# The place of the norm's last step in ScalarE's order, in a pipelined attention stage

## What was changed

The norm's last step of tile t-2 now stands in turn t, behind the copy of the turned probabilities of tile t-1. Before, the step of tile t-1 stood in turn t, behind the exponentials of tile t+1. The last tile's step is done behind the loop.

```diff
@@ -730,6 +730,8 @@
                 for t in TURNS:
                     if real(t - 1):
                         keep_probs(t - 1)
+                    if real(t - 2):
+                        norm.normed_on_scalar(act, t - 2)
                     if split_piece(t) is not None:
                         blocks.keep(act, split_piece(t), place())
                     if real(t + 2):
@@ -745,11 +747,11 @@
                         pairs(t + 2)
                     if real(t + 1):
                         exps(t + 1)
-                    if real(t - 1):
-                        norm.normed_on_scalar(act, t - 1)
                     if split_piece(t) is not None:
                         act.wait_ge(blocks.whole_kept, split_piece(t) + 1)
                         blocks.high(act, split_piece(t))
+
+                norm.normed_on_scalar(act, NT)
 
             @block.vector
             def _(dve):
```

## The program it belongs to

```python
xq = apply_rotary_emb((x @ Wq).reshape(b, s, 32, 16))
xk = apply_rotary_emb((x @ Wk).reshape(b, s, 8, 16))
xv = (x @ Wv).reshape(b, s, 8, 16)
scores = jnp.einsum('bhqd,bhkd->bhqk', xq, repeat(xk)) / math.sqrt(16)
scores = jnp.where(causal, scores, -jnp.inf)
probs = jax.nn.softmax(scores, axis=-1)
out = jnp.einsum('bhqk,bkhd->bqhd', probs, repeat(xv)).reshape(b, s, 512) @ Wo
x = _layernorm(x + out)          # x is (32, 64, 512): 2048 rows
```

## The kernel as it stood

| quantity | before |
|---|---|
| median of 3 runs | 1485.09 us (1477.99 to 1488.22) |
| the profiled execution | 1476.32 us, its slowest core's span 1474.5 us |
| 156 to 194 us (two turns): PE, DVE, ACT, POOL busy | 34.33, 28.05, 19.96, 18.50 us |
| the same stretch: granted PE clock | 0.78 |
| 270 to 300 us: granted PE clock | 0.94 |
| 60 to 360 us: ACT idle before xn, until POOL's shift | 54.4 us, 16 times |
| 60 to 360 us: PE idle before the attention product, until ACT's pT | 33.4 us, 8 times |

### Its profile

One profiled execution on the slowest core, in us unless ns is written; L12 is line 12 of the kernel. 1 busy time (PEld: TensorE's weight loads), 2 busy tenths in 40 slices (PEclk: granted clock), 3 DMA queues, 4 the chain that ended last, 5 costly groups with the idle time before them and its releaser, 6 DMA issues. The chain is left out here.

```text
span 1474.5 us, 34188 instructions; the slowest of 8 cores (1467.1 to 1474.5 us)
## 1 busy us (share of the span) xinstructions
PE 1123.6 (76%) x14792; PEld 680.2 (46%) x14792; DVE 1004.3 (68%) x1567; ACT 693.4 (47%) x1042; POOL 365.8 (25%) x268
## 2 busy tenths in 40 slices
PE   3788998854889899985599999920256998399957
PEld 1555555531566666664244434400034765133445
DVE  3777777761488778865676479968624999687733
ACT  2455555542456556643122289959424544134411
POOL 0554444541133223332000032224100021201100
PEclk9877778986699889986699999965577999659969
DMA  4111111002112121100210022235164575402010
GB/s 128 47 37 44 44 44 51 16 16 75 48 45 68 63 66 40 47 18 31 66 36 15 0 84 99 99 141 171 28 193 138 165 215 150 128 8 63 15 36 15
DMA packets 51154, 103.02 MB, mean 70 GB/s; under 512 B 7132, under 2 KB 10940, under 8 KB 49628
## 3 DMA queue, kind: packets, MB, share of 16 engines
q1 hardware_dynamic: 51004, 100.84, 21.5%
HBM read 78.54 MB, written 22.28 MB: 68 GB/s over the span
## 5 line engine op out<-in xcount | busy, mean ns | idle before, releaser
L1461 PE MATMUL f0g_ps_w<-f0g_xqT,f0w_wgu 128*128 128x512 f16 (+1 forms) x1056 | 234.6, 383 | 6.2 <-ACT f0g_up L1501 4.9
L1461 PEld LDWEIGHTS f0g_ps_w<-f0g_xqT,f0w_wgu 128*128 128x128 f16 (+1 forms) x1056 | 106.1, 101 | 130.4 <-ACT f0g_up L1501 7.3
L1331 POOL TENSOR_TENSOR c_pr<-c_pr,c_rs 128x1024 f32<-128x1024 f32 x32 | 60.5, 1910 | 187.7 <-DVE c_rs L1268 187.7
L1090 PE MATMUL c_ps_s<-c_kp,c_q 32*64 32x32 f32 x4096 | 81.2, 235 | 12.7 <-issue 12.6
L1090 PEld LDWEIGHTS c_ps_s<-c_kp,c_q 32*64 32x64 f32 x4096 | 76.2, 153 | 30.2 <-issue 30.1
L1195 ACT ACTIVATE c_pr<-c_dots 128x1024 f32<-128x1024 f32 x32 | 33.8, 1057 | 118.8 <-DVE c_dots L1258 118.8
L1805 PE MATMUL f0d_ps_y<-f0w_wd,f0d_op 128*128 128x512 f16 (+1 forms) x66 | 15.7, 403 | 95.1 <-DVE f0d_op L1819 95.1
L557 PE MATMUL a_ps_qkv<-a_w_all,a_xT 128*128 128x512 f16 (+1 forms) x384 | 74.3, 356 | 14.5 <-DVE a_xT L57 14.5
L1254 DVE TENSOR_REDUCE c_mx<-c_ps_s 128x32 f32<-128x1024 f32 x32 | 39.2, 1224 | 56.0 <-PE c_ps_s L1090 56.0
L1480 ACT ACTIVATE f_inner<-f0g_ps_w 128x512 f32<-128x512 f32 (+1 forms) x44 | 26.3, 597 | 90.8 <-PE f0g_ps_w L1461 90.8
L851 POOL TENSOR_TENSOR a_pr<-a_pr,a_rs 128x2048 f32<-128x2048 f32 x16 | 57.9, 3621 | 42.4 <-DVE a_rs L792 42.4
(11 more groups left out here) (351 smaller groups left out, 2770.1 us busy)
## 6 DMA issues: line engine op xcount, KB each, us to landing
up_scratch<-f0g_up SPq DMA_DIRECT2D x40, 256.0 KB, 2.0
f0p_up<-up_scratch SPq DMA_DIRECT2D x10, 1024.0 KB, 5.7
a_stage<-in_latent_q SPq DMA_DIRECT2D x8, 1024.0 KB, 8.5
a_stage<-in_latent_o SPq DMA_DIRECT2D x8, 1024.0 KB, 8.9
c_xt<-x_after SPq DMA_DIRECT2D x18, 256.0 KB, 3.1
c_ct<-in_ctx SPq DMA_DIRECT2D x18, 256.0 KB, 3.5
x_after<-c_xn SPq DMA_DIRECT2D x18, 256.0 KB, 2.5
a_xt<-in_x SPq DMA_DIRECT2D x16, 256.0 KB, 4.1
```

Source lines behind the costliest of these rows:

```text
L1090: mm = pe.matmul(ps_s[64 * u:64 * u + 64, r, n, :], q[part, turn % 2, 2 * n + u, :, :].rearrange("p h a -> p (h a)"), kp[part, turn % 2, a ...
L1331: nc.gpsimd.tensor_tensor(part, part, per_row(rs, g).unsqueeze(2).broadcast_to([P, 2 * SLOTS, SPAN]), ALU.mult).then_inc(probs_ready, 1)
L1461: mm = pe.matmul(ps_w[0:r, bank, :], wgu[:, a, m, c, it * P:it * P + r], xqT[:, b, c, bass.ds(g * D, D)], start=(c, a, b) == products[0], ...
```

## Forecast, written ahead of the run

TensorE was taken as the most used engine, idle behind ScalarE's late copy, with krep then bounding the output product. Six pairs 8 us plus last turns 9 us, less 1 for the clock, give 16 us: 1469 us, range 1460 to 1481.

## Measured

The edit saved 0.93% of the run time.

| quantity | before | changed |
|---|---|---|
| median of 12 runs | 1482.86 us | 1468.73 us |
| ratio (95% interval) | 1 | 0.9907 (0.9883 to 0.9931) |
| span of the slowest core, profiled execution | 1474.5 us (core 7) | 1464.7 us (core 6) |
| probabilities of tile 2 turned to those of tile 14, the slowest core | 222.06 us (78.56 to 300.62) | 220.12 us (78.72 to 298.84) |
| from there to the start of the last xn | 52.26 us (to 352.88) | 42.73 us (to 341.57) |

The time fell by 14.1 us; the interval lies clear of 1. In some executions of a kernel the cores of one die ran over 1% longer than the others, at a lower granted clock: the ratios leave such executions out, the medians do not. On the slowest core the stage ends 11.3 us sooner, and nearly all of that lies in its last turns: 9.5 us against 1.9 us in the twelve turns before them, less 0.2 us of a later start.

What follows compares the result with a forecast made beforehand.

Steps and rivals of the forecast that it cites:

- TensorE's wait of 3.03 us in every other turn goes in full: Ahead of the attention product: the cast and the copy of turned probabilities start without the shift, removing all 3.03 us.
- the norm's step costs nothing in its new place: On ScalarE, behind the copy of turned probabilities: nothing is added, since ScalarE does the same 16 activations.
- The rival: Norm ahead of copies that attend's output needs: 0.81 us exposed in 16 turns, nothing won, 1498 us; no separate chance given.
- only part of 3.03 us comes back in a pair of turns: At the output product: krep ends at 169.53, so it starts at about 170.2 instead of 171.83, 1.6 us sooner.
- a pair gives 1.3 us, six of them 8 us: Pairs of turns before the stage's end: 1.6 us each, less at the high clock, say 1.3 on average; six give 8.
- the last turns give 9 us: End of stage, no projection hiding the copy: waits of 8.10 and 4.81 shrink by about 5 and 3, last piece's turning 1.
- a denser TensorE may be granted a lower clock, for 1 us: TensorE's clock: work packed more densely may be granted a lower clock, so 1 us is taken off the gain.

## Review

### Why the prediction was right, and in one term wrong

Predicted were 1469 us, 16 us less than before; measured were 1468.73 us, 14.1 us less. The mechanism was right and the direction too, but that the time came so close is partly luck. The 16 us were taken from a median of 3 runs, 1485.09 us, and twelve gave 1482.86. And of the sum, 8 us in six pairs of turns and 9 us in the last turns less 1 us for the clock, the slowest core showed 1.9 and 9.5 us. Its stage ended 11.3 us sooner and its span was 9.8 us shorter (1474.5 to 1464.7), less than the medians differ, while the mean of the cores ended the stage 15.9 us sooner.

The main cause of the measured gain: ScalarE no longer holds the copy of the turned probabilities back behind a wait for the norm's shift. TensorE's idle time ahead of the attention product fell from 33.4 to 4.6 us in all, while 17.1 us of waiting for GpSimd's rotated queries (qk) arose. At the end of the stage, where no projection hides the copy, this counts almost in full: the stretch from the turning of tile 14's probabilities to the last normalised tile fell from 52.3 to 42.7 us on the slowest core. On what is taken to be a second chip, whose cores were at the full clock but for the stretches behind idle time, the stage ended 13.9 us sooner with the change made in those last turns alone (345.1 to 331.2 us, mean of the cores), and 8.7 us sooner with it in the first turns alone.

- That TensorE's wait of 3.03 us in every other turn goes in full, and that the norm's step costs nothing in its new place: right. The attention product followed the projection at once. The rival, the norm's 0.81 us exposed in all 16 turns and 13 us lost, did not come: only 2 of the 8 waits for the copied probabilities were left, both in the last turns.
- That only part of 3.03 us comes back in a pair of turns, as GpSimd's repeated keys (krep) bound the output product: right. TensorE waited 2.33 us for qk, which GpSimd makes just before krep, and the output product then started 1.3 us sooner within its turn (2.2 us in all, 0.9 of them from earlier turns). With GpSimd making both before it scales the probabilities a pair fell from 34.2 to 32.3 us.
- That a pair gives 1.3 us, six of them 8 us: this is the term that was mis-sized. On the slowest core six pairs gave 1.9 us. The start of the output product was sized well, but its length was taken from the rows as fixed. Behind the moved idle time the granted clock was at its lower level (0.50 to 0.54, that is 1.2 GHz), and the product took 4.86 us instead of 3.31, the turning of queries and keys 1.11 us each instead of 0.75 and 0.70: 2.3 us lost. Before, the same fall hit three small steps behind the attention product (0.98, 1.91 and 1.73 us, where 0.75, 1.22 and 1.36 are reached at 0.81), 1.3 us lost. Other cores of the same execution bear it out. Some pairs had the same wait of 2.3 us for qk, but the granted clock stayed at 0.81 behind it and the product at 3.32 us: such a pair took 35.70 us, against 37.56 where the product took 4.86 and 37.64 before the change. On the second chip, at the full clock outside the slow stretch, the product took 3.3 to 3.6 us in most such turns instead of 2.75, and the six pairs gave 9.0 us. With the idle time ahead of qk filled by twelve useless transposes the product was back at 2.75 us in most turns and six pairs another 4.5 us shorter, though the end of the stage lost 3.8 of that again.
- That the last turns give 9 us, in three idle times that shrink by 5, 3 and 1 us: right. They shrank by 5.5, 2.9 and 1.4 us, and the stretch by 9.5 on the slowest core. On cores of the second chip where the clock stayed at the full level through them they gave about 16; 3.3 us of that are two output products, which took 2.76 us each instead of 4.65 and 4.16.
- That a denser TensorE may be granted a lower clock, for 1 us: not borne out as it was meant. On the second chip the granted clock from 60 to 300 us was 0.92 to 0.93 before and 0.93 to 0.95 with the change, and with the useless transposes 0.94 to 0.96. The clock did cost more than 1 us on the slowest core, but by where the idle time lay: that set which products were slow.

The Trainium skill, "TensorE: Matmul & The Clock Gate", section "What's actually happening", states that the array's clock is throttled by default and that activity releases it, with 1.2 and 2.4 GHz as the two states. The traces agree in those two levels, 0.50 behind idle time and 1.00 in busy stretches of the second chip; a third, 0.81, stood in busy stretches of the first.

What stays open is this third value. In one profiled execution of each kernel there, four cores of the kernel before and six of the changed one had a granted clock of 0.81 around 178 us. On the second chip neither kernel had it in this stage, in one profiled execution each, nor did the four variants of the change there, so the change does not always bring it; whether it makes it likelier was not tried. Where it held, six pairs took 215 to 220 us with the change and 221 to 222 without; at the full clock 204 to 207 and about 215.

### What to carry to other kernels

When an engine runs its steps in a fixed order, look for a step that nobody waits for soon and that itself waits long, ahead of one that another engine needs now; moving it behind cost nothing here. Then follow the won time to the next wait, and ask which product will stand behind that wait: it may run at the lower clock, and a long product there can give back what was won, as 4.86 us instead of 3.31 did here. Look at the filling and draining turns apart from the steady ones, since waits that are hidden in one are bare in the other.

### What the runs showed of the hardware

```profile
core 1: us, PE busy (x), PEclk, DMA share, GB/s
176.00:180.00 4.00, 4.00 (x21) 0.81 0.22 66
core 2: us, PE busy (x), PEclk, DMA share, GB/s
176.00:180.00 4.00, 4.00 (x90) 1.00 0.01 2
```

The output product takes 3.31 us on the first and 2.75 us on the second. The Trainium skill, "TensorE: Matmul & The Clock Gate", section "Seeing it yourself", states that a peak-current limit takes a whole die to 13/16 of the clock once three of its cores run dense matmuls. 13/16 is 0.8125 and agrees with the 0.81; that the whole die is taken there does not agree with these rows, and the rows decide.

Idle time of one length did not always bring the clock down. In the changed kernel four cores at 0.81 (0, 1, 3 and 7) stood idle for 2.3 us ahead of the turned queries in each of the first four pairs; the clock stayed at 0.81 behind one of the four on each of them, with the output product at 3.32 or 3.33 us, and fell behind the other three, with products of 4.03 to 4.64 us. With GpSimd's order changed, one core stood idle for 2.1 to 2.3 us in each of six pairs, and the products behind took 4.36, 2.75, 4.42, 2.75, 4.44 and 2.75 us. What decides this was not found.

And the same program's last normalised tile of the stage began between 319.1 and 342.8 us on the eight cores of one execution of the changed kernel, while all of them do the same work. So a gain read from the slowest core of one trace (11.3 us here) and the mean of the cores (15.9 us) can differ by a good part of the gain itself.
